# A self-attention output projection in plain float32, or as three products of rounded parts

**Trace summary.** How to read it: one execution, slowest core, us unless ns; L and a number is a source line. 1 busy time by engine, 2 the same in 40 slices (tenths; PEclk the granted TensorE clock), 3 DMA queues, 4 the chain that set the end, 5 groups by cost and what they waited for, 6 DMA issues and landing times.

```text
span 968.4 us, 23259 instructions
## 1 busy us (share of the span) xinstructions
PE 887.6 (92%) x8784; PEld 683.9 (71%) x8784; DVE 632.8 (65%) x1180; ACT 358.9 (37%) x569; POOL 173.8 (18%) x198
## 2 busy tenths in 40 slices
PE   4478999999999999999999999999999999999874
PEld 3247687787868687787868687787868687776744
DVE  6336586766767586766767586766767586765542
ACT  2042524343352525343352525343352525334230
POOL 2001030302222030302222030302222030302111
PEclk9578999999999999999999999999999999988976
DMA  5740212204040312204040312204040312200000
GB/s 173 196 144 14 90 48 73 76 13 124 22 123 11 110 35 76 69 12 122 22 123 11 111 35 76 69 12 123 22 123 11 110 35 75 61 13 6 12 1 12
DMA packets 64303, 62.76 MB, mean 65 GB/s; under 512 B 9016, under 2 KB 60472, under 8 KB 63952
## 3 DMA queue, kind: packets, MB, share of 16 engines
q1 hardware_dynamic: 64272, 62.33, 21.5%
HBM read 41.04 MB, written 20.97 MB: 64 GB/s over the span
## 4 chain that ended last, share of the span: by engine, by line
issue 40%; PE 34%; DVE 13%; POOL 7%; SPq 2%; ACT 2%; DMA 1%; POOLq 0%; DVEq 0%; ACTq 0%
PE ps_B L407 15%; POOL cq_lo L1064 5%; PE ps_B L434 5%; PE ps_A L407 3%; DVE nmax L852 2%; PE ps_A L455 2%; DVE r L814 2%; PE ps_A L477 2%; PE ps_B L608 1%; SPq L320 1%; DVE h_f L963 1%; PE ps_B L633 1%; POOL rs L1037 1%; PE ps_B L588 1%; DVE mv L820 1%
## 5 line engine op out<-in xcount | busy, mean ns | idle before, releaser
L852 DVE TENSOR_REDUCE nmax<-ps_A 128x4 f32<-128x1024 f32 (+1 forms) x96 | 116.8, 1219 | 26.6 <-PE ps_A L455 24.4
L1064 POOL TENSOR_TENSOR cq_lo<-x,cq_hi 128x512 fp32r<-128x512 f32 x32 | 40.7, 1273 | 435.1 <-ACT cq_hi L764 435.1
L745 ACT COPY cv<-ps_B 120x512 f32<-120x512 f32 x32 | 18.8, 587 | 198.3 <-PE ps_B L434 198.3
L455 PE MATMUL ps_A<-mask_b,ident_b 128*128 128x256 bf16 (+1 forms) x384 | 92.0, 322 | 0.0
L407 PE MATMUL ps_B<-w_xo_hi,cq_hi 128*128 128x256 f32 x256 | 74.0, 289 | 9.0 <-POOL cq_lo L1064 9.0
L775 ACT ACTIVATE p_x<-ps_B 120x1024 f32<-120x1024 f32 x64 | 65.6, 1025 | 44.0 <-PE ps_B L593 43.3
L859 DVE STREAM_TRANSPOSE turned<-ps_A 128x512 f32<-128x512 f32 x32 | 22.8, 712 | 86.8 <-PE ps_A L510 86.8
L726 ACT ACTIVATE p_old<-ps_A 128x1024 f32<-128x1024 f32 x64 | 65.5, 1024 | 34.3 <-PE ps_A L455 34.3
L407 PE MATMUL ps_B<-x_hi,w_xq_hi 128*128 128x256 f32 x256 | 74.5, 291 | 0.0
L917 DVE TENSOR_REDUCE nmax_x<-ps_B 128x8 f32<-128x960 f32 x64 | 71.0, 1147 | 3.8 <-PE ps_B L573 3.7
L407 PE MATMUL ps_B<-w_xo_hi,cq_lo 128*128 128x256 f32 x256 | 72.3, 282 | 0.0
(11 more groups left out here) (140 smaller groups left out, 2213.4 us busy)
## 6 DMA issues: line engine op xcount, KB each, us to landing
q_st<-scr_q_hi SPq DMA_DIRECT2D x128, 64.0 KB, 2.1
k_st<-scr_k_hi SPq DMA_DIRECT2D x128, 64.0 KB, 2.1
x_T<-in_xT SPq DMA_DIRECT2D x16, 256.0 KB, 2.9
scr_q_hi<-q_hi SPq DMA_DIRECT2D x16, 256.0 KB, 3.1
scr_q_lo<-q_lo SPq DMA_DIRECT2D x16, 256.0 KB, 3.3
scr_k_hi<-k_hi SPq DMA_DIRECT2D x16, 256.0 KB, 3.4
scr_k_lo<-k_lo SPq DMA_DIRECT2D x16, 256.0 KB, 3.5
q_st<-scr_q_lo SPq DMA_DIRECT2D x64, 64.0 KB, 2.1
```

The costliest lines, as they stand in the source:

```text
L455: mm = nc.tensor.matmul(diag, ident_b[:], mask_b[:, which, 0:per, :], start=False, stop=True, skip_group_check=True)
L852: nc.vector.tensor_reduce(dst, src, AX.X, ALU.max, negate=True).then_inc(s, 1)
L1064: nc.gpsimd.tensor_tensor(lo, o_raw[n % 2][:], hi.bitcast(F32), ALU.subtract).then_inc(sems["pool_b"], 1)
```

**Old kernel.**

- time, median of 3 runs: 966.6 us (963.73 to 969.36)
- the profiled execution's own time: 970.21 us, span 968.4 us
- PE (TensorE) busy: 887.6 us, 92%
- DVE (VectorE) busy: 632.8 us, 65%
- ACT (ScalarE) busy: 358.9 us, 37%
- POOL (GpSimd) busy: 173.8 us, 18%
- granted TensorE clock, mean: 0.955 of full speed

**Computes.**

```python
out = jnp.einsum('bhqk,bhkd->bhqd', attn, v)
out = out.transpose(0, 2, 1, 3).reshape(B, T, D)
return out @ Wo.T                                   # the product that the change touches
...
x = _layernorm(x + _L0_attn_ref(x, Wq, Wk, Wv, Wo), axis=-1)
x = _layernorm(x + _L0_xattn_ref(x, ctx_768, ...), axis=-1)
x = _layernorm(x + _L0_ffn_ref(x, ...), axis=-1)
```

**Change tried.** The product R.wo uses rounded parts as the others do. `w_o` is split once, in the set-up, into `w_os`. `o_s` is split per batch into `o_p`: ScalarE writes the rounded copy, `o_hi0` behind the last exponential of self-attention (A.s5) and `o_hi1` in the step R.wo; GpSimd writes the rest, `o_lo0` in the step A.s5 and `o_lo1` in the step R.wo, ahead of that step's own `rstd` and behind that of S.wo. TensorE waits for `o_lo0` and `o_lo1` where it waited for `out0` and `out1`. VectorE may write `o_s` again once GpSimd has read it.

```diff
@@ -85,7 +85,8 @@
     "act_x": "x_hi q_hi k_hi".split(),
     "dve_x": "q_lo k_lo".split(),
     "pool_x": ["x_lo"],
-    "act_a": ["v", "mt"] + [f"e{n}" for n in range(6)],
+    "act_a": ["v", "mt"] + [f"e{n}" for n in range(6)] + ["o_hi0", "o_hi1"],
+    "pool_a": ["o_lo0", "o_lo1"],
     "dve_a": [f"m{n}" for n in range(6)] +
              [f"{w}{n}" for n in range(2) for w in ("turn", "rec", "den", "even", "odd", "out")],
     "dve_r": "add stat0 stat1 aggr0 aggr1 norm0 norm1".split(),
@@ -131,6 +132,7 @@
             return [sb(f"{name}_hi", shape, F32R), sb(f"{name}_lo", shape, F32R)]
         w_q, w_k, w_v = (pair(n, [P, KD, D]) for n in ("w_q", "w_k", "w_v"))
         w_o = sb("w_o", [P, H // 8, D])
+        w_os = pair("w_os", [P, H // 8, D])
         w_xq = pair("w_xq", [P, KD, H * DX])
         w_xk = sb("w_xk", [PC, KC, H * DX])
         w_xv = sb("w_xv", [PC, KC, H * DX])
@@ -164,6 +166,7 @@
         rec = sb("rec", [P, 2 * T // SLOT])
         den = sb("den", [P, 2, T])
         o_s = sb("o_s", [P, H // 8, T])
+        o_p = pair("o_p", [P, H // 8, T])
         odd = sb("odd", [P, T])
         value_rows = sb("value_rows", [P, 2])
 
@@ -517,11 +520,14 @@
                     S = slot("R", fill)
                     slot_free("R", fill, b)
 
-                    for ks, ready in (((0,), "out0"), ((1,), "out1")):
-                        wait(pe, "dve_a", b, ready)
+                    if not again:
+                        pe.wait_ge(w_split, 5)
+
+                    for ks, ready in (((0,), "o_lo0"), ((1,), "o_lo1")):
+                        wait(pe, "pool_a", b, ready)
                         for t in range(NT):
-                            mm = product_f32(S[:, t, 0:D], lambda k: o_s[:, k, t * P:(t + 1) * P],
-                                             lambda k: w_o[:, k, :], ks, first=ks[0] == 0, last=ks[-1] == H // 8 - 1)
+                            mm = product(S[:, t, 0:D], lambda p, k: o_p[p][:, k, t * P:(t + 1) * P],
+                                         lambda p, k: w_os[p][:, k, :], ks, first=ks[0] == 0, last=ks[-1] == H // 8 - 1)
                     mm.then_inc(sems["pe_r"], 1)
 
             def b_(fill, b, again):
@@ -614,7 +620,7 @@
                     S = slot("S", fill)
                     slot_free("S", fill, b)
                     if not again:
-                        pe.wait_ge(w_split, 8)
+                        pe.wait_ge(w_split, 9)
 
                     for ks, ready in ((range(0, 6), "o_lo2"), (range(6, 8), "o_lo3")):
                         wait(pe, "pool_b", b, ready)
@@ -724,6 +730,14 @@
                     else:
                         dst = p_new[:].rearrange("p j c -> p (j c)")
                     nc.scalar.activation(dst, S[:].rearrange("p k c -> p (k c)"), ACT.Exp, scale=HD ** -0.5).then_inc(s, 1)
+                    if n == 5:
+                        o_hi(0, b, again)
+
+            def o_hi(n, b, again):
+                wait(act, "dve_a", b, f"out{n}")
+                if again:
+                    wait(act, "pe_r", b - 1, "wo")
+                nc.scalar.copy(o_p[0][:, n], o_s[:, n]).then_inc(sems["act_a"], 1)
 
             def b_(fill, b, again):
                 S = slot("B", fill)
@@ -775,6 +789,10 @@
                     nc.scalar.activation(p_x[0:NK, n % 2].rearrange("p j c -> p (j c)"),
                                          S[0:NK].rearrange("p k c -> p (k c)"), ACT.Exp, scale=DX ** -0.5).then_inc(s, 1)
 
+            def r_(fill, b, again):
+                if fill == "wo":
+                    o_hi(1, b, again)
+
             def c_(fill, b, again):
                 S = slot("C", fill)
                 s = sems["act_c"]
@@ -797,13 +815,15 @@
                 act.wait_ge(set_pool, N_SET_POOL)
 
             def output_weights():
+                act.wait_ge(ld_plain, 16 * len(PLAIN))
+                nc.scalar.copy(w_os[0][:], w_o[:]).then_inc(w_hi_done, 1)
                 act.wait_ge(ld_w[4], 64)
                 for n in range(4):
                     nc.scalar.copy(w_xo[0][:, 2 * n:2 * n + 2], xwo_stage[n][:]).then_inc(w_hi_done, 1)
 
             split_hi(0)
             split_hi(1)
-            run_iterations(act, {-1: other_weights, 0: output_weights}, X=x_step, A=a, R=nothing, B=b_, S=nothing, C=c_)
+            run_iterations(act, {-1: other_weights, 0: output_weights}, X=x_step, A=a, R=r_, B=b_, S=nothing, C=c_)
 
 
         @block.vector
@@ -867,8 +887,8 @@
                     nc.vector.transpose(flat, rec[:].rearrange("p (k o) -> p k o", o=1).to_broadcast([P, 2 * T // SLOT, SLOT]))\
                         .then_inc(s, 1)
                     wait(dve, "dve_a", b, f"den{n}")
-                    if again and n == 0:
-                        wait(dve, "pe_r", b - 1, "wo")
+                    if again:
+                        wait(dve, "pool_a", b - 1, f"o_lo{n}")
 
                     for g, (dst, step) in enumerate(((o_s[:, n], "even"), (odd[:], "odd"))):
                         nc.vector.scalar_tensor_tensor(dst, S[:, 0, g * T:(g + 1) * T], value_rows[:, g:g + 1], den[:, g],
@@ -1019,8 +1039,10 @@
                                               w_f[0][:].bitcast(F32).rearrange("p k c -> p (k c)"), ALU.subtract))
 
             def output_weights():
+                dve.wait_ge(w_hi_done, 5)
+                nc.vector.tensor_tensor(w_os[1][:], w_o[:], w_os[0][:].bitcast(F32), ALU.subtract).then_inc(w_split, 1)
                 for n in range(4):
-                    dve.wait_ge(w_hi_done, 5 + n)
+                    dve.wait_ge(w_hi_done, 6 + n)
                     nc.vector.tensor_tensor(w_xo[1][:, 2 * n:2 * n + 2], xwo_stage[n][:],
                                             w_xo[0][:, 2 * n:2 * n + 2].bitcast(F32), ALU.subtract).then_inc(w_split, 1)
 
@@ -1043,8 +1065,20 @@
                         wait(pool, "pe_a", b - 1, "v")
                     nc.gpsimd.tensor_tensor(x_lo[:], x_T[:], x_hi[:].bitcast(F32), ALU.subtract).then_inc(sems["pool_x"], 1)
 
+            def o_lo(n, b, again):
+                wait(pool, "act_a", b, f"o_hi{n}")
+                if again:
+                    wait(pool, "pe_r", b - 1, "wo")
+                nc.gpsimd.tensor_tensor(o_p[1][:, n], o_s[:, n], o_p[0][:, n].bitcast(F32), ALU.subtract)\
+                    .then_inc(sems["pool_a"], 1)
+
+            def a(fill, b, again):
+                if fill == "s5":
+                    o_lo(0, b, again)
+
             def r_(fill, b, again):
                 if fill == "wo":
+                    o_lo(1, b, again)
                     wait_apart(pool, ("dve_r", b, "aggr1"))
                     rstd(mv1, ve1, rs1, "pool_r", b, "veps", "aggr1")
                 elif fill == "xn":
@@ -1082,7 +1116,7 @@
                 pool.wait_ge(set_pool, N_SET_POOL)
                 pool.wait_ge(set_dve, N_SET)
 
-            run_iterations(pool, {-1: ones_rows}, X=x_step, A=nothing, R=r_, B=b_, S=s_, C=c_)
+            run_iterations(pool, {-1: ones_rows}, X=x_step, A=a, R=r_, B=b_, S=s_, C=c_)
 
 
 def kernel(x, ctx_768, L0_attn_Wq, L0_attn_Wk, L0_attn_Wv, L0_attn_Wo, L0_xattn_Wq, L0_xattn_Wk, L0_xattn_Wv,
```

**After the run.** Slower: a run takes 5.3% more time than it did.

The kernel with the change takes **1,017.8 us** (median of 4 runs, 1,015.66 to 1,020.11) against 966.34 us before: the ratio is 1.053, 95% interval 1.051 to 1.055. It is slower by 51 us, where 994 us and a range of 984 to 1,004 us had been predicted. The profiled execution of the changed kernel has a span of 1,016.7 us, and the mean granted TensorE clock is 0.931 where it was 0.955.

The account below looks back on a forecast made before the run. The prediction took TensorE to bound this stretch. It added 26 us for the later second half of the projection and 2 us for ScalarE's copy to 966.6 us, giving 994.6 us; it predicted 994 us, range 984 to 1,004.

Parts of the forecast that it names:

- the order in GpSimd's queue opens a gap: Output projection: GpSimd's second subtraction, queued behind the other stage's normalisation scale, ends near 515.7; scores start 1.65 us later.
- the gap's term: Second half of the projection, waiting for GpSimd: 1.75 us a batch for fifteen batches, 26 us.
- The saving of the three products: Output projection on TensorE: twelve rounded products replace eight float32 instructions, saving about 0.35 us a batch, 5.5 us over sixteen.
- ScalarE's first copy: Between two exponentials: a copy estimated at 0.35 us delays the later one by 0.17 us, at most 3 us over sixteen batches.
- The strongest way to the other side: Later waits absorb each batch's 1.75 us, leaving the 0.35 us saving: 961 us; faster by over 0.5% got chance 0.03.

**Why the prediction was wrong.**

**The main cause, said outright.** The new subtraction of the projection's second half stands in GpSimd's queue behind an instruction that waits for something else, the scale of the cross-attention's norm. TensorE therefore idles 1.99 us in the middle of the projection, in fifteen batches, and at most of these gaps its granted clock falls to half for 3.4 or 6.8 us. Thirteen batch periods in the middle of the run grew by 44.0 us together: 25.7 us is the gap itself and 18.3 us is the slower clock. With that one subtraction moved ahead of the scale, and nothing else changed, the kernel took 966.96 us instead of 1,017.8, the time of the kernel before (966.38 us). With the wait alone put into the kernel before, and nothing of the change, it took 991.26 us.

**That the order in GpSimd's queue opens a gap: right.** The prediction put the end of the subtraction at 515.7 in the timeline of before, about 3.9 us behind the start of the scores ahead of the projection; it came 3.84 us behind them (484.01 + 0.72 against 480.89). The scores after the projection were to start 1.65 us late and start 1.61 us late. VectorE's residual sum was to shift by 1.9 us, and did by 1.94 (4.77 us behind the earlier residual sum instead of 2.83). The Trainium skill, PSUM — Partial Sum Buffer, "Engine vs sequencer instructions", says that ScalarE's, VectorE's and GpSimd's queues are strictly first in, first out. The trace agrees: an input ready at 478.51 was read at 484.01, as soon as the scale ahead of it was done.

**The size of the gap's term: a little small.** The prediction took 1.75 us a batch, a middle between TensorE's shift and VectorE's. The batches without a slow spell grew by 1.98 us (56.45 against 54.47). The next step waits for VectorE, so the larger shift is the one that counts. Over fifteen batches that is 30 us and not 26. With 30 us in its place the predicted sum would be 998 us, still inside the range of 984 to 1,004.

**The step that failed: the clock was left out.** The prediction added up waiting time and took every matmul's duration as it was before. But in ten of thirteen batches the granted clock fell to 0.50, which is the 1.2 GHz level instead of 2.4, as TensorE came out of the gap. That cost 18.3 us in these thirteen batches, and put the time out of the range. It is shown apart from the gap: with nine useless matmuls in it, which left 0.93 us of idle time, and the second half of the projection starting when it did, the clock stayed at 1.00 between 120 and 860 us and the kernel took 994.74 us. That this is nearly the predicted 994 is partly luck, since two errors cancel: the gap had been priced at 26 us where fifteen of that kernel's longer periods give 29, and ScalarE's copy at 2 us where it delays nothing at its place. The Trainium skill, TensorE: Matmul & The Clock Gate, "HAM oscillation — how this bites in real kernels", tells of a matmul kernel whose waits of some 3 to 5 us between bursts throw the clock back, so that each burst starts cold. The trace shows the same kind of loss at shorter gaps and less regularly: 3.4 or 6.8 us at half clock at gaps of 2.0 us, in ten of thirteen batches and not in all.

**The saving of the three products: TensorE works less, and the batches are no shorter.** Twelve rounded products were to be 0.35 us faster than eight float32 ones a batch, and the sum counted that as time won. With the subtraction early, TensorE did finish that much sooner, and then idled 0.61 us instead of 0.26 for VectorE's maximum; the scores started 3.18 us behind the earlier ones instead of 3.19. The row with those 0.26 us of waiting had been read; it said that VectorE releases TensorE there. In the changed kernel GpSimd sets when the second half starts, so only that half's share of the saving, an estimate of 0.17 us, comes behind the gap. With the subtraction early and the product in plain float32 the kernel took 969.74 us, 2.8 us more than with three products, so some of the 5.5 us forecast for sixteen batches may arrive outside the steady batches; where is not shown.

**ScalarE's first copy: no delay at that place.** It was to delay the next exponential by 0.17 us a batch, up to 3 us in all. With the subtraction early, that exponential still starts 1.22 us behind the one ahead of it (499.04 and 500.26), as before the change (499.34 and 500.56), and the batches are as long as before. ScalarE starts an instruction before the one ahead of it has ended: the copy started 0.93 us behind an exponential of 1.03 us and took only 0.29 us of pace, where the prediction added its whole estimated length of 0.35 us. What all the copies, subtractions and waits of the split cost together is not nothing: with them early and the product in plain float32, the kernel took 3.4 us more than the kernel before.

**The strongest way to the other side,** that later waits absorb the shift, did not come about: nothing of the 1.98 us is given back within a batch.

**What to carry to other kernels.**

When work is added to an engine that is mostly idle, look at what stands ahead of it in that engine's queue, not at its busy share: GpSimd was busy 18% of the time, and one instruction of 0.72 us, put behind a wait for another stage, cost 51 us; with it moved ahead of that wait the kernel was as fast as before. When a forecast has a bounded engine idle in the middle of its work, price the clock too: look in the traces at the granted clock behind gaps of that length, and give the range room for it. And a saving on an engine counts only if that engine's next instruction doesn't already wait for another.

**What the runs showed of the hardware.**

- Gaps of 2.0 us in otherwise busy TensorE work went with a fall of the granted clock to 0.50 in ten of thirteen batches, and left it at 1.00 in three, with the same instructions around them (1.99 us at 482.8, no spell; 2.00 us at 539.25, a spell of 3.4 us). Gaps of 0.86 to 0.99 us (the gap half filled) and of 1.15 us (the wait alone) brought none between 120 and 860 us. Which of the longer gaps are followed by a spell was not settled.
- A spell lasted 3.4 or 6.8 us, and added 1.0 or 2.6 us to a batch, less than half of its length. TensorE's wait of 0.26 us for VectorE, ahead of the next transposes, stands in the three batches without a spell and is gone in the ten with one; what else takes up the difference was not taken apart.
- A float32 matmul of 128x128 by 256 columns shows as two records, which start 0.216 us apart, 0.43 us in all; three products of rounded parts are 0.34 us of pace. The three are faster, by 0.35 us over a projection of four such matmuls, worked out from this pace.
